# Matrix powers in a graph-network kernel: another order of the beginning, with the matrix turned on TensorE

## The diff under test

`adj` is now loaded first, ahead of everything but the small weights, and its transpose, which only the degrees of the second layer still want, in one load after the first two inputs. `crow` and `MT` are gone. The rows are scaled at once; TensorE turns the sixteen 128x128 blocks of `Mn` into four PSUM banks, and ScalarE and VectorE take the high and low parts of the transpose from there. All low parts of the beginning are VectorE's; GpSimd has none. The first two row blocks of the power are written as three parts (high times high, low times high, high times low) over two banks each, with a wait ahead of each part. The products of the layer and the bias go behind them, ahead of row blocks 2 and 3. Nine products of the identity with itself, into a PSUM bank that nothing reads, are put between the early waits of TensorE (`busy`). The order of ScalarE's copies and row sums and of VectorE's work follows.

```diff
@@ -155,9 +155,6 @@
         xl = sb("xl", [P, 2, NT, D], F32R, s0)
 
 
-        at_first = ExitStack()
-        MT = sb("MT", [P, NT, N], F32, at_first)
-        at_first.close()
         Vh = sb("Vh", [P, 2, BABY, N], F32R, s0)
         Vl = sb("Vl", [P, 2, BABY, N], F32R, s0)
 
@@ -200,7 +197,6 @@
         idt, idt1 = carve(P), carve(P)
         tflat = tsum[:, :, :].rearrange("p u n -> p (u n)")
         Eb = [tflat[:, 0:GIANT * P], tflat[:, GIANT * P:2 * GIANT * P], carve(GIANT * P)]
-        crow = Cb[:, :, :].rearrange("p t n -> p (t n)")[:, 0:N]
         s0.close()
 
 
@@ -338,7 +334,7 @@
             return p >= 2 and st > 0
 
 
-        POWERBANK, FCBANK, BIASBANK = (0, 1, 2, 6), (3, 4), (1, 2)
+        POWERBANK, FCBANK, BIASBANK, TURNBANK = (6, 6, 6, 1), (3, 4), (1, 2), (2, 4, 7, 0)
 
         def fc_power(k):
 
@@ -346,7 +342,7 @@
 
         def b_power(k):
 
-            return ps[:, BIASBANK[(k - 1) // 4], (k - 1) % 4 * P:((k - 1) % 4 + 1) * P] if k else ps[:, 7, 0:P]
+            return ps[:, BIASBANK[(k - 1) // 4], (k - 1) % 4 * P:((k - 1) % 4 + 1) * P] if k else ps[:, 0, P:2 * P]
 
         def part_bank(n, t):
 
@@ -364,10 +360,8 @@
         def _(sp):
 
             sp.dma_start(first, ins["first"]).then_inc(s["ld_w"], 16)
-            sp.dma_start(crow, ins["L0_gnn_alpha_train"].partition_broadcast(P)).then_inc(s["ld_row"], 16)
-            for tile, name, loaded in ((adjT, "adjT", ld_adjt), (adj, "adj", ld_adj)):
-                for t in range(NT):
-                    sp.dma_start(tile[:, t, :], ins[name][t * P:(t + 1) * P, :]).then_inc(loaded[t], 16)
+            for t in range(NT):
+                sp.dma_start(adj[:, t, :], ins["adj"][t * P:(t + 1) * P, :]).then_inc(ld_adj[t], 16)
 
             def load_x(n):
 
@@ -375,8 +369,10 @@
                 sp.dma_start(xs[:, u, :, :], ins["x"][n].rearrange("(t p) d -> p t d", p=P)).then_inc(ld_x[u], 16)
                 sp.dma_start(xsT[:, u, :], ins["xT"][n]).then_inc(ld_xt[u], 16)
 
+            sp.wait_ge(ld_adj[1], 16)
             load_x(0)
             load_x(1)
+            sp.dma_start(adjT[:, :, :], ins["adjT"].rearrange("(t p) m -> p t m", p=P)).then_inc(s["ld_adjt"], 16)
             sp.dma_start(later, ins["later"]).then_inc(s["ld_late"], 16)
             sp.dma_start(kept[:, :], ins["kept"]).then_inc(s["ld_late"], 16)
             for n in range(2, B):
@@ -432,14 +428,6 @@
                 pool.tensor_tensor(out_v, ve_v, e, ALU.pow).then_inc(s_rs, 1)
 
 
-            for t in range(NT - 1):
-                pool.wait_ge(s["m_hi"], t + 1)
-                pool.tensor_tensor(Ml[:, 0, t, :], MT[:, t, :], Mh[:, 0, t, :].bitcast(F32), ALU.subtract)\
-                    .then_inc(s["m_lo"], 1)
-            pool.wait_ge(s["mn_hi"], 1)
-            pool.tensor_tensor(Mnl[:, 0, :], Mn[:, 0, :], Mnh[:, 0, :].bitcast(F32), ALU.subtract)\
-                .then_inc(s["mn_lo"], 1)
-
             pool.wait_ge(s["d_deg"], 3)
             pool.tensor_tensor(dg[:, 5, :], dg[:, 4, :], mhalf[:, 0:4], ALU.pow).then_inc(s["d_inv"], 1)
 
@@ -496,29 +484,23 @@
 
             act.wait_ge(s["ld_w"], 16)
             act.activation(sig, alpha_c, ACT.Sigmoid).then_inc(s["m_sig"], 1)
-            act.wait_ge(s["ld_row"], 16)
-            act.activation(crow, crow, ACT.Sigmoid).then_inc(s["m_sig"], 1)
-
-            for k, (a, z) in enumerate(((0, 1), (1, 2), (2, 4))):
-                act.wait_ge(s["p_pe"], k + 1)
-                copy(Wp[:, a * P:z * P], ps[:, POWERBANK[k], 0:(z - a) * P], "p_act")
 
             for t in range(NT):
-                act.wait_ge(s["m_t"], 2 * (t + 1))
-                copy(Mh[:, 0, t, :], MT[:, t, :], "m_hi")
+                if t < 3:
+                    a, z = ((0, 1), (1, 2), (2, 4))[t]
+                    act.wait_ge(s["p_pe"], t + 1)
+                    copy(Wp[:, a * P:z * P], ps[:, POWERBANK[t], 0:(z - a) * P], "p_act")
+                act.wait_ge(s["m_row"], t + 1)
+                copy(Mnh[:, t, :], Mn[:, t, :], "mn_hi")
+
+            for t in range(NT):
+                act.wait_ge(s["m_tr"], NT * (NT - 1) + t + 1)
+                copy(Mh[:, 0, t, :], ps[:, TURNBANK[t], :], "m_hi")
             act.wait_ge(s["p_pe"], 4)
             copy(Wp[:, 4 * P:], ps[:, POWERBANK[3], :], "p_act")
-            for t in range(NT):
-                act.wait_ge(s["m_row"], t + 1)
-                copy(Mnh[:, t, :], Mn[:, t, :], "mn_hi")
 
             act.wait_ge(ld_x[0], 16)
             copy(xh[:, 0, :, :], xs[:, 0, :, :], "x_hi")
-
-            act.wait_ge(s["e_mm"], 2)
-            for i in range(EI):
-                copy(Eb[i % BABY][:, i // BABY * P:(i // BABY + 1) * P], b_power(STEPS - i), "e_b",
-                     scale=float(comb(STEPS, i)))
 
             act.wait_ge(s["mn_lo"], NT)
             for t in range(NT):
@@ -530,12 +512,23 @@
                 act.wait_ge(s["m_mm"], NT * (q - 1) + t + 1)
                 copy(Mh[:, q, t, :], ps[:, m_bank(q, t), :], "m_hi")
 
-            for t in range(NT):
+            def row_sum(k):
+
+                return act.activation(adj[:, k, :], adj[:, k, :], ACT.Copy, accum_out=dg[:, 0, k:k + 1])
+
+            for t in range(2):
                 power_hi(1, t)
-                if t == 0:
-                    for k in range(NT):
-                        sums = act.activation(adj[:, k, :], adj[:, k, :], ACT.Copy, accum_out=dg[:, 0, k:k + 1])
-                    sums.then_inc(s["d_row"], 1)
+            for k in range(2):
+                row_sum(k)
+
+            act.wait_ge(s["e_mm"], 2)
+            for i in (EI - 1, *range(EI - 1)):
+                copy(Eb[i % BABY][:, i // BABY * P:(i // BABY + 1) * P], b_power(STEPS - i), "e_b",
+                     scale=float(comb(STEPS, i)))
+            row_sum(2)
+            row_sum(3).then_inc(s["d_row"], 1)
+            for t in range(2, NT):
+                power_hi(1, t)
 
             act.wait_ge(s["ld_late"], 32)
             copy(w1h[:, :], w1t, "w1_hi")
@@ -800,22 +793,12 @@
             dve.tensor_scalar(cdt, sig, 0.5 * DT, None, ALU.mult).then_inc(s["m_c"], 1)
             dve.wait_ge(s["m_c"], 1)
             dve.tensor_scalar(dgm, cdt, -1.0, 1.0 - DT, ALU.mult, ALU.add).then_inc(s["m_c"], 1)
-            dve.wait_ge(s["m_sig"], 2)
-            dve.tensor_scalar(crow, crow, 0.5 * DT, None, ALU.mult).then_inc(s["m_c"], 1)
             dve.wait_ge(s["c_ident"], 2)
             dve.tensor_scalar(idt, ident[:, :], DT, None, ALU.mult).then_inc(s["m_c"], 1)
             dve.tensor_scalar(idt1, ident[:, :], 1.0 + DT, None, ALU.mult).then_inc(s["m_c"], 1)
 
 
-            dve.wait_ge(s["m_c"], 3)
-            for t in range(NT):
-                blk = MT[:, t, t * P:(t + 1) * P]
-                dve.wait_ge(ld_adjt[t], 16)
-                dve.tensor_tensor(MT[:, t, :], adjT[:, t, :], crow, ALU.mult).then_inc(s["m_t"], 1)
-                dve.wait_ge(s["m_t"], 2 * t + 1)
-                dve.scalar_tensor_tensor(blk, ident[:, :], dgm[:, t:t + 1], blk, ALU.mult, ALU.add)\
-                   .then_inc(s["m_t"], 1)
-
+            dve.wait_ge(s["m_c"], 2)
             for t in range(NT):
                 blk = Mn[:, t, t * P:(t + 1) * P]
                 dve.wait_ge(ld_adj[t], 16)
@@ -824,18 +807,19 @@
                 dve.scalar_tensor_tensor(blk, ident[:, :], dgm[:, t:t + 1], blk, ALU.mult, ALU.add)\
                    .then_inc(s["m_row"], 1)
 
-            dve.wait_ge(s["m_hi"], NT)
-            sub(Mh[:, 0, NT - 1, :], Ml[:, 0, NT - 1, :], MT[:, NT - 1, :], "m_lo")
-            for t in range(1, NT):
+            for t in range(NT):
                 dve.wait_ge(s["mn_hi"], t + 1)
                 sub(Mnh[:, t, :], Mnl[:, t, :], Mn[:, t, :], "mn_lo")
+            for t in range(NT):
+                dve.wait_ge(s["m_hi"], t + 1)
+                sub(Mh[:, 0, t, :], Ml[:, 0, t, :], ps[:, TURNBANK[t], :], "m_lo")
             dve.wait_ge(s["x_hi"], 1)
             sub(xh[:, 0, :, :], xl[:, 0, :, :], xs[:, 0, :, :], "x_lo")
 
 
 
             dve.wait_ge(s["p_act"], 4)
-            dve.wait_ge(s["m_c"], 5)
+            dve.wait_ge(s["m_c"], 4)
 
             def power_lo(q, t):
 
@@ -851,6 +835,7 @@
                 if j == STEPS // 2:
 
                     power_lo(1, 0)
+                    power_lo(1, 1)
                 for i in range(STEPS - j):
 
                     if j > 1:
@@ -869,9 +854,11 @@
                     dve.scalar_tensor_tensor(coefficient(i), fc_power(STEPS - i), float(comb(STEPS, i)), base,
                                              ALU.mult, ALU.add).then_inc(s["e_sum"], 1)
                 else:
+
+                    dve.wait_ge(s["e_b"], 1)
                     dve.tensor_copy(coefficient(i), fc_power(0)).then_inc(s["e_sum"], 1)
 
-            for t in range(1, NT):
+            for t in range(2, NT):
                 power_lo(1, t)
 
             dve.wait_ge(s["u_mm"], 1)
@@ -909,6 +896,7 @@
 
             def degrees():
 
+                dve.wait_ge(s["ld_adjt"], 16)
```

(99 more changed lines are left out.)

## The program it belongs to

```python
def _L0_gnn_ref(x, adj_mx, alpha_train, w, d, fc_in_w, fc_in_b, vt):
    x0 = jax.lax.stop_gradient(x)
    h = jnp.einsum('bnd,ed->bne', x, fc_in_w) + fc_in_b
    alph = jax.nn.sigmoid(alpha_train)[:, None]
    w_eff = w * jnp.clip(d, 0.0, 1.0) @ w.T
    dt = jnp.float32(1.0 / 8)
    def euler_step(h, _):
        ax = jnp.einsum('nm,bmd->bnd', adj_mx, h)
        f = alph * 0.5 * (ax - h) + h @ w_eff - h + x0
        return (h + dt * f, None)
    h, _ = jax.lax.scan(euler_step, h, None, length=8)
    return h
...
x = _layernorm(x + _L0_gnn_ref(x, adj, ...))   # Euler steps
x = _layernorm(x + _L1_gnn_ref(x, adj, ...))   # normalised adjacency, two batch norms
x = _layernorm(x + _L2_gnn_ref(x, adj, ...))   # attention
x = _layernorm(x + _L3_gnn_ref(x, adj, ...))   # two graph products, four LSTM skips
```

## Where the time went without the edit

| what | value |
|---|---|
| time, median of 3 | 520.2 us |
| profiled execution, its own time | 520.43 us |
| its span on the slowest core | 518.6 us (all cores 516.3 to 518.6) |
| TensorE (PE) busy | 495.3 us, 96% |
| weight loads (PEld) busy | 404.7 us, 78% |
| VectorE (DVE) busy | 298.5 us, 58% |
| ScalarE (ACT) busy | 220.6 us, 43% |
| GpSimd (POOL) busy | 43.2 us, 8% |
| chain that ended last | PE 86%, DVE 6%, ACT 3%, DMA 1% |

### Profiler output for the unedited kernel

How to read it: one execution, slowest core, us unless ns; L and a number is a source line. 1 busy time by engine, 2 the same in 40 slices (tenths; PEclk the granted TensorE clock), 3 DMA queues, 4 the chain that set the end, 5 groups by cost and what they waited for, 6 DMA issues and landing times.

```text
span 518.6 us, 6455 instructions; the slowest of 8 cores (516.3 to 518.6 us)
## 1 busy us (share of the span) xinstructions
PE 495.3 (96%) x2310; PEld 404.7 (78%) x2310; DVE 298.5 (58%) x789; ACT 220.6 (43%) x454; POOL 43.2 (8%) x74
## 2 busy tenths in 40 slices
PE   2799999999999999999999999999999999999995
PEld 1488999989889899898998987888874445766884
DVE  3969745445474444564545668766667355623565
ACT  3662222212142322352122514676658845246764
POOL 0400000000030000200001201100001001200004
PEclk9899999999999999999999999999999999999999
DMA  7301111201101101011000000014003000010001
GB/s 235 91 2 40 42 40 42 66 16 40 42 0 42 40 2 59 24 40 42 0 2 0 1 0 2 1 23 140 1 1 94 7 1 1 2 41 1 0 1 41
DMA packets 15536, 16.43 MB, mean 32 GB/s; under 512 B 1168, under 2 KB 11024, under 8 KB 15504
## 3 DMA queue, kind: packets, MB, share of 16 engines
q1 hardware_dynamic: 15504, 16.02, 10.3%
HBM read 14.97 MB, written 0.52 MB: 30 GB/s over the span
## 4 chain that ended last, share of the span: by engine, by line
PE 86%; DVE 6%; ACT 3%; DMA 1%; POOL 1%; issue 1%; POOLq 0%; SPq 0%; DVEq 0%
PE banks L1369 16%; PE banks L1368 16%; PE banks L1367 16%; PE banks L1470 6%; PE banks L1472 5%; PE banks L1471 5%; PE banks L1578 5%; PE banks L1710 5%; PE banks L1394 5%; ACT wide L755 2%; DMA Cb<-in_L_gnn_alpha_train 1%; PE banks L1618 1%; PE banks L1362 1%; PE banks L1735 1%; DVE Mn L824 1%
## 5 line engine op out<-in xcount | busy, mean ns | idle before, releaser
L1369 PE MATMUL banks<-Eh,Vl 128*128 128x384 f32 x192 | 64.3, 335 | 0.0
L1367 PE MATMUL banks<-Eh,Vh 128*128 128x384 f32 x192 | 64.3, 335 | 0.0
L1368 PE MATMUL banks<-El,Vh 128*128 128x384 f32 x192 | 64.2, 335 | 0.0
L1369 PE MATMUL banks<-Mh,xl 128*128 128x512 f32 x128 | 50.1, 391 | 0.0
L1367 PE MATMUL banks<-Mh,xh 128*128 128x512 f32 x128 | 50.1, 391 | 0.0
L1368 PE MATMUL banks<-Ml,xh 128*128 128x512 f32 x128 | 50.0, 391 | 0.0
L969 DVE TENSOR_TENSOR S<-banks,Cb 128x256 f32<-128x256 f32 x64 | 27.1, 423 | 37.4 <-PE banks L1369 37.4
L494 ACT ACTIVATE S2h<-S 128x512 fp32r<-128x512 f32 (+1 forms) x19 | 10.7, 565 | 80.5 <-DVE xn L971 80.5
L551 ACT ACTIVATE xn<-xn,znm,zrs 128x128 f32<-128x128 f32 x64 | 26.4, 483 | 34.5 <-DVE znm L944 34.5
L494 ACT ACTIVATE Vh<-banks 128x512 fp32r<-128x512 f32 x32 | 19.2, 599 | 45.5 <-PE banks L1369 45.5
L774 DVE TENSOR_TENSOR Vl<-banks,Vh 128x512 fp32r<-128x512 f32 x32 | 22.1, 691 | 27.8 <-ACT Vh L494 27.8
(11 more groups left out here) (242 smaller groups left out, 1068.3 us busy)
## 6 DMA issues: line engine op xcount, KB each, us to landing
xs<-in_x SPq DMA_DIRECT2D x16, 256.0 KB, 2.7
xsT<-in_xT SPq DMA_DIRECT2D x16, 256.0 KB, 3.0
LW<-in_lw SPq DMA_DIRECT2D x4, 512.0 KB, 7.5
adjT<-in_adjT SPq DMA_DIRECT2D x4, 256.0 KB, 7.6
adj_rows<-in_adj SPq DMA_DIRECT2D x4, 256.0 KB, 7.8
adjm<-in_adj SPq DMA_DIRECT2D x1, 1024.0 KB, 6.8
spare<-xn SPq DMA_DIRECT2D x16, 32.0 KB, 1.9
early<-in_later SPq DMA_DIRECT2D x1, 384.0 KB, 6.5
```

The costliest lines, as they stand in the source:

```text
L1367: pe.matmul(dst, lh, rh, start=(k == 0), stop=False)
L1368: pe.matmul(dst, lh, rl, start=False, stop=False)
L1369: mm = pe.matmul(dst, ll, rh, start=False, stop=(k == len(pairs) - 1))
```

## Measured

Run time went down by 0.87%.

The changed kernel takes 515.87 us in the median, against 520.26 us before; the ratio is 0.9913, with a 95% interval of 0.9904 to 0.9921. That is 4.4 us by the medians and 4.5 us by the ratio. A few executions of either kernel come out slower (527 to 573 us before, 521 to 583 us after), and the ratio leaves them out.

The account below looks back on a forecast made before the run. The prediction took TensorE to bound the kernel nearly throughout, except at the beginning. 20 + 4 + 5.4 put the power's end at 29.4 us against 34.0 before, about 5 us saved: likeliest 515.2 us, range 512.0 to 518.2.

Parts of the forecast that it names:

- the first products of the power start at about 12 us: Beginning: 1 MB lands at about 7 us, scalings end near 10, ScalarE's copies release the first products at about 12 us.
- the eight low parts, all on VectorE, come in time: Beginning, VectorE: eight subtractions end near 15.5 us, about when the third part of the power wants them.
- the layer and bias products cost about 4 us in their new place: Between the power's halves on TensorE: eight passes cost 3.8 us with a little for the small ones, formerly in idle time.
- the step on the clock: First 24 products of the power: identity products may lift part of the 1.9 us lost at clock 0.69, but loss kept.
- The sum: Beginning, through the power: 20 us for the first 24 products, 4 for layer and bias, 5.4 for the second 24: 29.4 us.
- the last step: After the power: all that follows on TensorE is unchanged, so about 5 us saved.
- the beginning: Stretch through the 48 products of the power: forecast to end at 29.4 us, against 34.0 us before.

## Looking back

### Why the prediction was right

The forecast was 515.2 us, the time 515.87 us. The main cause of the gain is the earlier start of the first matrix power: in the profiled executions its first product moves from 21.27 to 12.74 us on the slowest core, because only one matrix of 1 MB has to land and be scaled ahead of it, and because GpSimd no longer holds VectorE up meanwhile. The early landing and the single scaling are both needed in this order of work. With the loads put back as before, the first scaling waits until 12.29 us in place of 5.58 and the kernel takes 1.0044 of the time before; with the turning on TensorE undone and the transpose loaded and scaled again, 1.0007, a part of which is TensorE's lower clock after its longer wait. Either way nothing of the gain is left.

- That the first products of the power start at about 12 us was right: 12.74 us on the slowest core, 10.1 to 12.7 over all eight.
- That the eight low parts, all on VectorE, come in time was right: done at 14.70 us (forecast 15.5), wanted at 16.81.
- That the layer and bias products cost about 4 us in their new place was right: 3.9 us, and made twice they cost 3.9 us more at the end. They were done before while TensorE waited for the scaled matrices; once that wait is gone, they are on the path. This is where nearly half of the 8.5 us went by which the power starts earlier (21.27 to 12.74).
- Wrong was the step on the clock, "the waits between them are long, so I keep the loss" of 1.9 us. The sum even rounded up: 12 + 5.4 + 1.9 is 19.3, not the 20 us at which it had the first 24 products end; they ended at 18.78. The 48 products of the power took 11.5 us in place of 12.77, and the granted clock from 21 to 24 us was 1.00 where it had been 0.69. What is left above the 10.9 us of full pace goes with TensorE's waits for ScalarE's copies of the transpose (0.24 to 0.30 us, three times), not with the clock. But it isn't the nine identity products that did it: without them the 24 first products took 5.47 us on the slowest core, and the kernel 0.9893 of the time before, no slower than with them (0.9913). The turns and filter powers themselves keep TensorE at work. That the old wait had cost clock was true: with TensorE's wait of 2.6 us ahead of the power filled by eleven identity products, and nothing else changed, the kernel before gained 1.1 us (ratio 0.9978).
- Wrong too was the last step, that all that follows on TensorE is unchanged. 5.9 us were won at the first product with the input `x`, which follows the power; 5.2 us of span and 4.9 us of time arrived in these profiled executions, and the medians of all executions are 4.4 us apart. On one core 0.7 us of the lead went in the batch statistics of the second layer and behind them; what took it stays open. By luck the two misses went against each other: the beginning ended 1.3 us sooner than forecast (28.13 against 29.4 us) and less of it arrived, so the sum came out closer than its terms.
- One mechanism of the old beginning was not named at all: four of VectorE's pieces that met GpSimd's subtractions took 1.23 to 1.49 us in place of 0.35 to 0.48. With those four subtractions moved to VectorE, and loads and scalings as before, the power started at 17.5 us in place of 21.27, the clock stayed at 1.00, and the kernel before gained 2.5 us (0.9952). So nearly half of the earlier start, and about half of the gain, could be had without touching the loads. The change takes this away too; it overlaps with the shorter list of scalings and with the clock, so the parts don't add up.

The page "SBUF — State Buffer" of the Trainium skill, in "SBUF: two separate sides", says that VectorE and GpSimd share a pair of ports as an exclusive lock, not as shared bandwidth. The trace agrees: a piece of VectorE begun at 18.45 us, beside a subtraction of GpSimd from 17.97 to 19.53 us, ended at 19.68 us, behind it.

### What to carry to other kernels

Count the bytes that must land before the first long product, and load those first and alone: a second copy in another layout can cost more than making it on an engine that waits anyway. Before that, look for pieces of work that take two or three times their usual time beside another engine; moving that other work may give half the gain for a small edit. Work that fills a wait for nothing becomes path as soon as the wait is cut, so subtract it from the gain before it is hoped for. Before products are added to hold TensorE's clock, see whether the useful work of the new order holds it already.

### What the runs showed of the hardware

- A load lands later when others are issued right behind it: with the broadcast row and the transpose right behind the four row blocks, the last block's scaling started at 8.8 to 9.8 us over the eight cores, against 7.7 to 8.8 us where the next loads wait for the second block. (With the layer and bias products made twice, in a run that also waits for the second block, one core of eight was late as well, at 9.68 us, so single cores overlap.)
- In the kernel before, four subtractions of GpSimd on 128x512 took about 1.5 us each and held back four pieces of VectorE by 0.9 to 1.0 us each, (1.24 - 0.35) to (1.49 - 0.48); VectorE does the same subtraction in 0.62 us (2.49 for four).
- In one execution the eight cores don't receive the same load at the same time: the first scaling of the changed kernel started between 4.2 and 5.6 us, and its power between 10.1 and 12.7 us, while the time is that of the slowest.
